# Softmax sums of self-attention in four lanes of 32 rows instead of two of 64

## The diff under test

The sums of each head go into two lanes of 32 rows, one for the first 256 queries and one for the others, and bank 7 and `sums` are used in their first 256 columns only. The turning of `sums` covers two blocks of 128 columns instead of four, and the inversion reads the lanes in the new order. `LANE` is 32 and `lane[n]` is rows 32n to 32n + 31.

```diff
 def add_sums(g):
                 if g % PAIRS == 0:
-                    nc.vector.tensor_copy(sums[:, :], bank[7]).then_inc(sum_added.up(), 1)
+                    nc.vector.tensor_copy(sums[:, 0:BANK // 2], bank[7][:, 0:BANK // 2]).then_inc(sum_added.up(), 1)
                 else:
                     need_at(sum_added, g)
-                    nc.vector.tensor_tensor(sums[:, :], bank[7], sums[:, :], ALU.add).then_inc(sum_added.up(), 1)
+                    nc.vector.tensor_tensor(sums[:, 0:BANK // 2], bank[7][:, 0:BANK // 2], sums[:, 0:BANK // 2], ALU.add)\
+                        .then_inc(sum_added.up(), 1)
 def invert(b, late, one):
-                turned = one.rearrange("p (i h n) -> p i h n", i=RT, h=2)
-                for half in range(2):
-                    last = nc.vector.reciprocal(rnat[:, :, half, lo:hi], turned[:, :, half, lo:hi])
+                turned = one[:, 0:BANK // 2].rearrange("p (i h q n) -> p h q i n", i=RT // 2, h=2, q=2)
+                for h in range(2):
+                    last = nc.vector.reciprocal(rnat[:, :, h, lo:hi].rearrange("p (q i) n -> p q i n", q=2),
+                                                turned[:, h, :, :, lo:hi])
 def sum_keys(g):
-                for h, half in enumerate(halves):
-                    last = mm(bank[7][half, :], one_col[:, D1 - 1 - p:2 * D1 - 1 - p], ksum[:, h, :],
-                              start=True, stop=True)
+                for n in range(2 * 2):
+                    h, part = divmod(n, 2)
+                    last = mm(bank[7][lane[n], 0:BANK // 2], one_col[:, D1 - 1 - p:D1 - 1 - p + LANE],
+                              ksum[:, h, part * BANK // 2:(part + 1) * BANK // 2], start=True, stop=True)
 def turn_sum_rows(b, late, one):
-                for i in range(RT):
+                for i in range(RT // 2):
                     last = nc.tensor.transpose(one[:, i * P:(i + 1) * P], sums[:, i * P:(i + 1) * P], ident[:, :])
```

## What the kernel has to compute

```python
def _attention(x, ctx, wq, wk, wv, wo, bo):
    q = (x @ wq).reshape(B, N, HEADS, DHEAD).transpose(0, 2, 1, 3)
    ...
    sim = jnp.einsum('bhid,bhjd->bhij', q, k) * SCALE
    attn = jax.nn.softmax(sim, axis=-1)
    out = jnp.einsum('bhij,bhjd->bhid', attn, v)
    out = out.transpose(0, 2, 1, 3).reshape(B, N, INNER)
    return out @ wo + bo
```

## Baseline

| what | value |
|---|---|
| time, median of 3 (lowest, highest) | 1286.71 us (1286.10, 1287.83) |
| time of the profiled execution | 1286.62 us |
| its span | 1284.9 us |
| busy over the span: PE, DVE, ACT, POOL | 94%, 62%, 39%, 38% |
| chain that ended last: PE, DVE | 83%, 10% |
| stretch 341 to 925 us (self-attention): PE busy | 572.12 us of 584 |
| the same stretch: DVE, ACT, POOL busy | 367.24, 231.54, 288.38 us |

### One profiled run, no edit

The page is one execution under the profiler, slowest core; times in us unless marked ns, Lnnn a source line. Parts: engine busy times, 40 slices in busy tenths (PEclk is TensorE's granted clock), DMA queues, the critical chain, the costliest instruction groups (busy, mean ns, idle before and its releaser), DMA issues.

```text
span 1284.9 us, 19043 instructions
## 1 busy us (share of the span) xinstructions
PE 1207.0 (94%) x7508; PEld 749.8 (58%) x7508; DVE 795.8 (62%) x1543; ACT 495.9 (39%) x723; POOL 486.0 (38%) x282
## 2 busy tenths in 40 slices
PE   6799898998999999999999999999997999999898
PEld 5344344435555666556665566655665676767677
DVE  5344555667686656755567555676316878778584
ACT  2344544343444333443333433344314434343211
POOL 3220817131854444444444545445602333222100
PEclk9575878669999999999999999999999899999899
DMA  5010101000000000000000000002000000000000
GB/s 133 1 42 1 42 1 44 9 0 1 1 1 1 1 1 1 1 21 1 1 1 1 4 19 1 1 1 77 7 24 10 13 11 1 1 1 1 1 11 31
DMA packets 17718, 16.68 MB, mean 13 GB/s; under 512 B 4427, under 2 KB 15071, under 8 KB 17631
## 3 DMA queue, kind: packets, MB, share of 16 engines
q1 hardware_dynamic: 15200, 13.84, 3.9%
q10 hardware_dynamic: 2431, 1.63, 0.5%
HBM read 14.15 MB, written 1.31 MB: 12 GB/s over the span
## 4 chain that ended last, share of the span: by engine, by line
PE 83%; DVE 10%; issue 4%; ACT 2%; DMA 0%; POOL 0%; SPq 0%; POOLq 0%; DVEq 0%; ACTq 0%
PE scores L1875 10%; PE scores L1835 8%; PE scores L1513 6%; PE scores L1471 5%; PE scores L1817 4%; PE scores L2055 4%; PE scores L1908 3%; PE scores L1839 3%; PE scores L1900 3%; PE scores L1472 3%; PE scores L1473 3%; PE scores L1474 3%; PE scores L2133 3%; PE scores L2121 3%; PE scores L1886 3%
## 5 line engine op out<-in xcount | busy, mean ns | idle before, releaser
L1239 DVE TENSOR_REDUCE nmax<-scores 128x2 f32<-128x1024 f32 x160 | 195.2, 1220 | 55.7 <-PE scores L1817 55.5
L812 ACT ACTIVATE prob<-scores 128x1024 f32<-128x1024 f32 x108 | 105.6, 1026 | 168.9 <-PE scores L1839 168.9
L653 ACT ACTIVATE attnT<-scores 13x512 f32<-13x512 f32 (+2 forms) x142 | 83.7, 589 | 209.3 <-PE scores L1875 91.8
L601 POOL TENSOR_TENSOR ksum<-prob 128x1024 f32<-128x1024 f32 x27 | 64.9, 2403 | 244.0 <-PE scores L1886 198.1
L625 POOL TENSOR_TENSOR prob<-prob,inv 128x616 f32<-128x616 f32 x40 | 50.7, 1269 | 194.4 <-DVE inv L1388 194.4
L1875 PE MATMUL scores<-prob,vals 128*64 128x512 f32 x432 | 104.0, 601 | 0.0
L812 ACT ACTIVATE probT<-scores 128x1024 f32<-128x1024 f32 x52 | 50.9, 1026 | 83.5 <-PE scores L1839 83.5
L1817 PE MATMUL scores<-k_hi,q_hi 64*128 64x512 f32 x320 | 72.3, 446 | 2.2 <-DVE nmax L1239 1.2
L1835 PE MATMUL scores<-q_hi,k_hi 64*128 64x512 f32 x320 | 64.8, 398 | 7.2 <-issue 6.4
L1002 DVE TENSOR_TENSOR probT<-scores,prob 73x512 f32<-73x512 f32 x60 | 41.0, 683 | 48.3 <-PE scores L1513 36.4
L1839 PE MATMUL scores<-mrow,ones_r 64*128 64x512 f32 x320 | 64.8, 397 | 3.0 <-DVE mrow L1245 3.0
(11 more groups left out here) (321 smaller groups left out, 2738.5 us busy)
## 6 DMA issues: line engine op xcount, KB each, us to landing
resid<-x ACTq DMA_DIRECT2D x4, 320.0 KB, 7.3
w2v<-L_xattn_a_wv SPq DMA_DIRECT2D x1, 1280.0 KB, 6.7
w2k<-L_xattn_a_wk SPq DMA_DIRECT2D x1, 1280.0 KB, 5.4
out<-attnT SPq DMA_DIRECT2D x4, 320.0 KB, 2.5
wo<-L_xattn_a_wo SPq DMA_DIRECT2D x1, 800.0 KB, 4.9
w2o<-L_xattn_a_wo SPq DMA_DIRECT2D x1, 800.0 KB, 7.0
w_room<-L_xattn_a_wq SPq DMA_DIRECT2D x2, 320.0 KB, 3.1
w_room<-L_xattn_a_wq SPq DMA_DIRECT2D x8, 80.0 KB, 2.9
```

The costliest lines, as they stand in the source:

```text
L601: nc.gpsimd.tensor_tensor(total, a[:, 0:2 * BANK], a[:, 2 * BANK:4 * BANK], ALU.add)\
L653: nc.scalar.activation(out, in_, ACT.Copy, scale=scale).then_inc(done.up(), 1)
L812: nc.scalar.activation(ring[(2 * g + c // 2) % 3][:, half:half + 2 * BANK], two, ACT.Exp)\
L1239: nc.vector.tensor_reduce(nmax[:, g % 2, i, 0:D1 + 1:D1], scores[:, 0:2, :], X, ALU.max, negate=True)\
```

## Expected

The prediction took TensorE to bound the steady self-attention stretch. Shorter key sums (14.4 us over 40 pairs) and sixteen fewer transposes (2.3 us) summed to 16.7 us saved, giving 1270 us, range 1264 to 1281 us.

## Timing with the edit

The kernel now needs 1.2% less time.

The changed kernel takes 1271.07 us (median of 4 runs, 1268.83 to 1273.77) against 1287.03 us (median of 4, 1286.10 to 1287.83): 15.96 us less, a ratio of 0.9877 with a 95% interval of 0.9852 to 0.9902. Run a second time beside another experiment it took 1272.70 us against 1287.78 us, 0.9874 (0.9857 to 0.9891). The profiled executions have spans of 1284.9 us before and 1267.1 us after.

A forecast was written before the change was run, and what follows sets the result against it.

The forecast's parts named there:

- The bound: Steady self-attention: TensorE is the chain of waits throughout, 16.17 us a head pair; shortening its work saves once per 40 pairs.
- VectorE off the path: Self-attention sums: VectorE's addition halves its 512 columns, off the path, with no saving counted.
- Four lanes side by side at full clock: Key sums: four lanes each stream 256 columns, 0.43 us if all four run side by side.
- its two rows: First stage: four-lane norms, eight records of 512 columns, 1.87 us; two records of a single matmul beside them, 1.72 us.
- The rival by which four streams can't be fed at full clock: Key sums: milder rival, only the transposes are won, 1284 us; no chance of its own given.
- The price of four lanes: Key sums: eight loads and records instead of four, 0.50 us against 0.86 us, saving 0.36 us a pair, 14.4 us.
- a pace of 0.059 us: Spreading the inverses: 32 records, each with its load, in 1.90 us; eight at that pace need 0.47 us.
- The turned sums: Turning of the sums: sixteen of 32 transposes fall away, 2.3 us at the 0.58 us of four turned row maxima.
- The strongest rival: Key sums: narrow loads don't overlap, 137 ns each, eight take 1.10 us; kernel near 1294 us; chance of slower 0.06.
- its two terms: Self-attention: shorter key sums, 14.4 us over 40 pairs, and sixteen fewer transposes, 2.3 us; together 16.7 us.

## Review

### Why the prediction was right, and which term was off

The direction and the time were right: 1270 us was forecast, within 1264 to 1281 us, and 1271.07 us was measured. Step by step:

- The bound. The forecast said that the steady stretch of self-attention hangs on TensorE alone, so that a shorter TensorE piece shortens the kernel once for each of 40 pairs of heads. This held. The chain of waits shows the sums at 0.57 us instead of 0.86 us. **The main cause of the faster kernel is this: four lanes of 256 columns run side by side and take TensorE 0.29 us less than two lanes of 512, 40 times, 11.6 us.** With the lanes alone, the longer addition and the longer turning put back, the stage from the first sums to the last was still 9.7 us shorter than before, and the two turned blocks that were put back explain 1.5 us of what was missing.
- VectorE off the path. The forecast gave its halved addition nothing. This held too, although it saves VectorE 10.7 us, nearly as much as the lanes save TensorE: the kernel before with only the addition shortened took 1287.54 us against 1286.83 us beside it. With the addition alone put back in the changed kernel, the stage was as long as without, 578.1 us, apart from one pair in which the clock differed.
- Four lanes side by side at full clock. The forecast took this from a stretch at lower clock (0.50 by the windows of its two rows, the level of 1.2 GHz; the page's slice gave about 0.6). At a clock of 1.00 the sums took 0.36 us with 128 columns in each lane and 0.57 us with 256: 0.21 us for 128 columns in all four lanes, as much as two lanes took for 128 columns (0.86 us for 512, 0.43 us for 256). The rival by which four streams can't be fed at full clock falls.
- The price of four lanes. Here the prediction missed. It took 0.50 us for the sums, from a pace of 0.059 us for each of eight records and loads, and a skew between lanes: 14.4 us over 40 pairs. The sums measured 0.57 us, 11.6 us over 40 pairs. The pace was the wrong reason, as eight records fit into 0.36 us with fewer columns. A nearer sign was in its own rows: the norms of the first stage in four lanes took 0.15 us more than one matmul (1.87 against 1.72 us). The forecast read this as 9%, but added whole to the 0.43 us of the columns it gives 0.58 us. What the forecast left out is that lanes of 32 rows follow the values' lanes of 64: the sums start 0.53 us after the last matmul of the values began, not 0.43 us, and their weights are no longer loaded ahead. With two lanes of 64 rows and 256 columns the weights were loaded ahead, the distance was 0.43 us, and the sums took 0.43 us. That is 0.10 of the 0.14 us over the bare columns. Whether the norms' 0.15 us come from the same step was not tried.
- The turned sums. 2.3 us were forecast for sixteen transposes less, from the 0.58 us of another four transposes; the sums' own 0.44 us fell to 0.22 us at eight places, 1.8 us.
- The strongest rival. It feared that each narrow load takes its 137 ns by itself and that the kernel slows to 1294 us. The narrow loads took 108 ns each and overlapped: eight of them begin and end within 0.16 us.

The two measured terms make 13.4 us, and the measured difference is 15.96 us (12.6 to 19.0 by its interval). The forecast sum was 16.7 us, so its total came nearer to the median than its two terms did to theirs: that is luck. The first two profiles put the remainder ahead of the stage (3.7 us) and behind it (2.6 us, of which 0.5 us are the last sums and the last turned blocks). Over all eight profiles neither follows the change. The first sums start at 326.1 and 327.4 us in the two with the old lanes and the old columns, and between 323.7 and 331.6 us in the six others; behind the last sums lie 349.5 and 349.7 us, and between 347.0 and 351.2 us.

### What to carry to other kernels

Where a chain of waits is one engine throughout, the price of an instruction in that chain is what counts: an equal saving on another engine was worth nothing. Sums over partitions with a one-column weight use few rows of the output, so they can be spread over four lanes with a quarter of the columns of work in each; count the columns as one lane's, as they measured here, and add the cost of changing the lanes' width against the matmuls before. To see that cost, look whether the weight loads still begin ahead of the matmuls they serve.

### What the runs showed of the hardware that was not expected

The stage ahead of the change, the same in all kernels, ended at another time in each profile, and the granted clock there differed. The busy times between 20 and 320 us (window, length, then PE, PEld, DVE, ACT and POOL busy with instructions, the granted clock, DMA share, GB/s), first of the changed kernel, then of the changed kernel with VectorE's addition put back to 512 columns:

```profile
20.00:320.00 300.00, 267.83 (x1381) 132.82 (x1379) 165.97 (x329) 127.29 (x195) 97.54 (x50) 0.76 0.06 15
```

```profile
20.00:320.00 300.00, 270.60 (x1338) 132.68 (x1338) 161.74 (x323) 123.90 (x191) 92.22 (x47) 0.72 0.06 15
```

At 0.76 the first sums start at 323.7 us, at 0.72 at 331.6 us: a spread of 8 us, half of the measured difference, from a stage that the change does not touch. The six other profiles lie between, at 0.74 to 0.76. In the stage of the change, too, the clock was lower for a short while in some profiles. The windows of the pair after the 24th sums, first in the changed kernel's first profile, then in its second:

```profile
681.60:699.80 18.20, 16.40 (x90) 9.38 (x88) 14.10 (x25) 6.99 (x9) 8.48 (x5) 0.91 0.00 1
```

```profile
684.60:701.60 17.00, 15.07 (x90) 8.58 (x88) 14.10 (x25) 6.89 (x9) 8.47 (x5) 1.00 0.00 1
```

The pair with the clock at 0.91 took 1.2 us more for the same work. In all eight profiles it took 16.8 to 17.3 us at 1.00 (three of them) and 18.1 to 18.7 us at 0.91 (five), with the old lanes as with the new. TensorE waits once for 1.7 us in that pair in both profiles above; from 692 to 695 us, after the wait, the clock was 0.56 in the first; in the second it stayed at 1.00 through the pair. Why it fell in one alone was not tried. So a difference of a few microseconds between two kernels of this kind is better read from the stage in the trace than from two medians.
